# A convolution and expert layer on one core: both convolution halves ahead of the logits, the last images' gathers at other steps, seven places for weights, bias added per image

**Trace summary.** How to read it: one execution, slowest core, us unless ns; L and a number is a source line. 1 busy time by engine, 2 the same in 40 slices (tenths; PEclk the granted TensorE clock), 3 DMA queues, 4 the chain that set the end, 5 groups by cost and what they waited for, 6 DMA issues and landing times.

```text
span 2941.4 us, 57488 instructions
## 1 busy us (share of the span) xinstructions
PE 2163.1 (74%) x16934; PEld 1844.8 (63%) x16934; DVE 2218.5 (75%) x8368; ACT 1601.7 (54%) x4490; POOL 1802.4 (61%) x5638
## 2 busy tenths in 40 slices
PE   7888888988888888898988889865453454544445
PEld 6777777777777777777777777743233444434445
DVE  6889999999999999999999999976332435434332
ACT  6777777777777777777777777622221122212212
POOL 5666777777777777777777777776503443324410
PEclk9999999999999999999999999987676767767767
DMA  4444444444444444444444444343569999999999
GB/s 152 144 142 134 148 132 151 140 142 148 133 151 135 146 144 137 151 135 147 143 138 149 135 149 138 136 136 108 180 210 366 380 401 379 403 393 383 400 390 410
DMA packets 211528, 605.99 MB, mean 206 GB/s; under 512 B 20240, under 2 KB 22608, under 8 KB 178320
## 3 DMA queue, kind: packets, MB, share of 16 engines
q1 hardware_dynamic: 181520, 442.90, 43.4%
q10 hardware_dynamic: 17408, 134.22, 11.1%
q0 software_dynamic: 12288, 25.19, 2.7%
HBM read 324.31 MB, written 277.94 MB: 205 GB/s over the span
## 4 chain that ended last, share of the span: by engine, by line
DVE 30%; DMA 21%; PE 19%; POOL 13%; ACT 9%; issue 7%; SPq 1%; DVEq 0%; POOLq 0%; ACTq 0%
DVE Y L629 8%; DMA Y<-row_scratch 7%; DVE st L636 6%; PE bank L888 6%; POOL z L374 6%; DVE st L621 6%; DMA out_dram<-Y 5%; PE bank L858 4%; ACT bank L496 3%; DVE cidx L653 3%; DVE cand L651 2%; DMA tok_scratch<-G,RU_all 2%; PE bank L850 2%; ACT zT L487 2%; DMA tok_scratch<-Y,RU_all 2%
## 5 line engine op out<-in xcount | busy, mean ns | idle before, releaser
L374 POOL TENSOR_SCALAR z<-Y,pr 128x128 f32<-128x128 f32 x2048 | 728.4, 375 | 26.5 <-POOL pr L367 0.2
L487 ACT ACTIVATE zT<-Y,pr 128x128 f32<-128x128 f32 x1984 | 653.6, 393 | 13.7 <-POOL pr L367 13.4
L629 DVE SCALAR_TENSOR_TENSOR Y<-bank,pr,Y 128x128 f32<-128x128 f32 x2048 | 572.2, 342 | 98.0 <-PE bank L850 93.1
L471 ACT ACTIVATE x2c<-bank 128x512 f32<-128x512 f32 x512 | 300.3, 587 | 478.7 <-PE bank L858 478.7
L1001 PE MATMUL bank<-ident,X 128*128 128x128 f32 x2048 | 297.3, 315 | 352.5 <-DVE Y L831 130.3
L850 PE MATMUL bank<-BT,X 128*128 128x128 f32 x4096 | 544.1, 277 | 0.3 <-DVE Y L629 0.3
L880 PE MATMUL bank<-zT 128*128 128x128 f32 x4096 | 505.8, 276 | 18.6 <-ACT zT L487 18.6
L1001 PEld LDWEIGHTS bank<-ident,X 128*128 128x128 f32 x2048 | 280.0, 166 | 369.9 <-DVE Y L831 134.0
L850 PEld LDWEIGHTS bank<-BT,X 128*128 128x128 f32 x4096 | 503.0, 194 | 0.7 <-DVE Y L629 0.5
L880 PEld LDWEIGHTS bank<-zT 128*128 128x128 f32 x4096 | 479.0, 192 | 25.9 <-ACT zT L487 25.8
L888 PE MATMUL bank<-x2c,gwT 128*64 128x512 f32 x1024 | 285.9, 630 | 267.7 <-ACT bank L496 266.6
(11 more groups left out here) (130 smaller groups left out, 2499.9 us busy)
## 6 DMA issues: line engine op xcount, KB each, us to landing
X<-in_x_dram SPq DMA_DIRECT2D x256, 512.0 KB, 4.2
tok_scratch<-Y SPq DMA_DIRECT2D x256, 512.0 KB, 4.0
X<-tok_scratch SPq DMA_DIRECT2D x64, 2048.0 KB, 17.7
out_dram<-Y ACTq DMA_DIRECT2D x64, 2048.0 KB, 12.3
X<-in_L_ffn_weight_dram SPq DMA_DIRECT2D x32, 1024.0 KB, 11.3
Y<-row_scratch SPq DMA_DIRECT2D x32, 128.0 KB, 28.4
G<-tok_scratch,RU_all POOLq DMA_INDIRECT x176, 2.6
eout_scratch<-Y SPq DMA_DIRECT2D x16, 64.0 KB, 8.2
```

The costliest lines, as they stand in the source:

```text
L374: ins = pool.tensor_scalar(z2[:, (2 * a + h) % 3, i % 4, :], Y[:, a % RY, i, :], pr[:, a % RP, 8 + i:9 + i], 1.0, ALU.mult, ALU.mult)
L487: ins = act.activation(zT[:, w % 2, 4 * h + i, :], Y[:, w % RY, 4 * h + i, :], ACT.Copy, scale=pr[:, t % RP, 4 * h + i:4 * h + i + 1])
L629: ins = dve.scalar_tensor_tensor(tile, bank[h][:, (i % 4) * 128:(i % 4 + 1) * 128], pr[:, (a - 18) % RP, i:i + 1], tile, ALU.mult, ALU.add)
```

**Old kernel.**

| | before |
|---|---|
| time, median of 3 runs | 2936.44 us (2934.73 to 2937.09) |
| profiled execution, its own time | 2943.3 us |
| its span | 2941.4 us |
| VectorE / TensorE / GpSimd / ScalarE busy | 2218.5 / 2163.1 / 1802.4 / 1601.7 us |
| the same in the main loop, 150 to 2000 us (1850 us) | 1726.1 / 1595.9 / 1392.8 / 1297.9 us |
| DMA engines' busy share, 150 to 2000 us | 0.44 |
| DMA engines' busy share, 2500 to 2941 us (write-back) | 0.98, 397 GB/s |
| granted TensorE clock, 150 to 2000 / 2500 to 2941 us | 0.99 / 0.72 |

**Computes.**

```python
# x: (B=16, C=128, 128, 128); conv w: (128, 128); E=64 experts, H=512, O=128, K=8
# layer norm over channels, then a "convolution" through the Gram matrix
xf   = ln_c(x).reshape(B, C, N)
gram = einsum('bcn,bdn->bcd', xf, xf) / N
x    = x + einsum('oc,bcn->bon', w, einsum('bcd,bdn->bcn', gram, xf))
# tokens: every expert picks its K best of the 16,384 tokens of each image
t      = to_tokens(x);  tn = ln_t(t)
probs  = softmax(tn @ gate_w.T + gate_b, axis=tokens)
topv, topi = top_k(probs, K)                     # per image and expert
pooled = einsum('bked,bke->bed', tn[topi], topv) # weighted sum of the K picked rows
h      = gelu(concat(pooled, 1) @ weight1)       # per expert, 128+1 -> 512
out    = concat(h, 1) @ weight2                  # per expert, 512+1 -> 128; the last row is the bias
t[topi] += out * topv                            # scatter-add into the picked rows
```

**Change tried.** On TensorE the convolution's two halves of a chunk stand next to each other ahead of the logits (all chunks but the first of an image). The gathers, statistics, weighing and sums of the last three images get steps of their own (`fetched_at`, `taken_at`, `turned_at`); for the last image the row numbers are handed over in pairs and each pair is gathered as soon as it is there, and the loop ends at step 270 instead of 287. Expert weights have seven places instead of five; the two new ones are loaded when the loop's buffers are free. The experts' output bias is no longer added to all images in one pass that ScalarE then copies out image by image; VectorE adds it per image into the patch's operand.

```diff
...
-LAST = NCH - NG + TURN
+LATE_FETCH = {B - 3: NCH - NG, B - 2: NCH - 7}
+LATE_TAKEN = {B - 3: NCH - 11, B - 2: NCH - 2, B - 1: NCH + 11}
+LATE_TURN = {B - 3: NCH - 8, B - 2: NCH + 1, B - 1: NCH + 14}
+LAST = NCH + 14
...
+NS = 7
...
-        W1 = [Xf[:, s * 4096:s * 4096 + 2048].rearrange("p (e h) -> p e h", e=EQ) for s in range(NW)]
-        W2 = [Xf[:, s * 4096 + 2048:s * 4096 + 4096].rearrange("p (e a o) -> p e a o", e=EQ, a=HC) for s in range(NW)]
+        Wf = [Xf[:, s * 4096:(s + 1) * 4096] for s in (1, 2, 3, 4, 0)] + [Yf[:, s * 4096:(s + 1) * 4096] for s in range(NS - NW)]
+        W1 = [w[:, 0:2048].rearrange("p (e h) -> p e h", e=EQ) for w in Wf]
+        W2 = [w[:, 2048:4096].rearrange("p (e a o) -> p e a o", e=EQ, a=HC) for w in Wf]
...
+        last_gathered = [sem(f"last_gathered{q}") for q in range(K // 2)]
...
+        def fetched_at(b, k):
+
+            if b == B - 1:
+                return NCH + 6 + k // 2
+            return LATE_FETCH[b] + k // 2 if b in LATE_FETCH else b * NG + FETCH + k
+
+        def taken_at(b):
+
+            return LATE_TAKEN.get(b, b * NG + TAKEN)
+
+        def turned_at(b):
+
+            return LATE_TURN.get(b, b * NG + TURN)
...
-                s = (g + 1) % NW
+                s = g % NS
...
-                if b is not None:
+                if b is not None and b < B - 1:
...
+            for g in range(NW, NS):
+                load_w(g)
+            sp.wait_ge(rows_ready, B + 3)
+            sp.dma_start(rowd[B - 1], R_all[:, B - 1, :]).then_inc(rows_stored, 16)
...
-                if g + NW < NQ:
+                if g + NS < NQ:
                     sp.wait_ge(down_done, g + 1)
-                    load_w(g + NW)
+                    load_w(g + NS)
...
+                if b == B - 1:
+                    pool.wait_ge(rows_ready, B + k // 2)
...
+                                        ).then_inc(gathered if b < B - 1 else last_gathered[k // 2], 16)
...
-                b = at(t, TAKEN + 1)
-                if b is not None:
-                    weights(b)
-                for part in range(4):
-                    b = at(t, TAKEN + 1 + part)
-                    if b is not None:
-                        weigh(b, part)
-                for k in range(K):
-                    b = at(t, FETCH + k)
-                    if b is not None:
-                        gather(b, k)
+                for b in range(B):
+                    if t == taken_at(b) + 1:
+                        weights(b)
+                    for part in range(4):
+                        if t == taken_at(b) + 1 + (part if b < B - 3 else part // 2 if b < B - 1 else 0):
+                            weigh(b, part)
+                    for k in range(K):
+                        if t == fetched_at(b, k):
+                            gather(b, k)
...
-            def ob_copies(b):
-
-                act.wait_ge(patch_done, b)
-                if b == 0:
-                    act.wait_ge(o2_ready, 1)
-                    act.wait_ge(ob_zero, 1)
-                for h in range(2):
-                    part = slice(h * E, (h + 1) * E)
-                    ins = act.activation(Ob[h][part, :], O2[part, b, :], ACT.Copy)
-                ins.then_inc(ob_ready, 1)
-
-            ob_copies(0)
-            ob_copies(1)
             for b in range(B):
-                if b + 2 < B:
-                    ob_copies(b + 2)
...
+                if b == B - 1:
+                    dve.tensor_copy(RU_all[:, b, k0:k0 + 2], R_all[:, b, k0:k0 + 2]).then_inc(rows_ready, 1)
...
-                    dve.wait_ge(gathered, 128 * (b + 1))
-                    for k in range(K):
-                        ins = dve.bn_stats(st[:, t % 2, 16 + k, :], G[:, k, :])
+                for b in range(B):
+                    if t == taken_at(b):
+                        for k in range(K):
+                            if b == B - 1 and k % 2 == 0:
+                                dve.wait_ge(last_gathered[k // 2], 32)
+                            elif k == 0:
+                                dve.wait_ge(gathered, 128 * (b + 1))
+                            ins = dve.bn_stats(st[:, t % 2, 16 + k, :], G[:, k, :])
...
+            def expert_rows(b):
+
+                dve.wait_ge(patch_done, b)
+                for h in range(2):
+                    part = slice(h * E, (h + 1) * E)
+                    ins = dve.tensor_tensor(Ob[h][part, :], O2[part, b, :], W2b[part, :], ALU.add)
+                ins.then_inc(ob_ready, 1)
+
             dve.wait_ge(o2_loaded, 32)
-            dve.tensor_tensor(O2, O2, W2b.unsqueeze(1).to_broadcast([128, B, O]), ALU.add).then_inc(o2_ready, 1)
+            dve.wait_ge(ob_zero, 1)
+            expert_rows(0)
             patch_add(0)
+            expert_rows(1)
             patch_add(1)
+            expert_rows(2)
             for b in range(B):
                 if b + 2 < B:
                     patch_add(b + 2)
+                if b + 3 < B:
+                    expert_rows(b + 3)
...
+                pe.wait_ge(pooled_ready, b)
...
                 if has_after(t) and not late:
                     conv(t, 0)
+                    conv(t, 1)
                 if has_after(t - 3):
                     logits(t - 3)
...
-                if has_after(t) and not late:
-                    conv(t, 1)
...
```

More of the change, by code:

```diff
@@ L170, in build @@
         pooled_ready = sem("pooled_ready")
-        w_loaded = [sem(f"w_loaded{s}") for s in range(NW)]
+        w_loaded = [sem(f"w_loaded{s}") for s in range(NS)]
         b_loaded = sem("b_loaded")
@@ L177, in build @@
         o_stored = [sem(f"o_stored{s}") for s in range(2)]
-        o2_loaded, o2_ready = sem("o2_loaded"), sem("o2_ready")
+        o2_loaded = sem("o2_loaded")
         rb_loaded = [sem(f"rb_loaded{s}") for s in range(2)]
@@ L205, in is_gather_chain @@
         def is_gather_chain(t):
-            return t >= TAKEN and (t - TAKEN) % NG == 0 and (t - TAKEN) // NG < B
+            return any(t == taken_at(b) for b in range(B))
+        def fetched_at(b, k):
[6 more added lines that the diff above has]
+            return LATE_TURN.get(b, b * NG + TURN)
         def at(t, offset):
@@ L385, in gather @@
                                         in_offset=bass.IndirectOffsetOnAxis(ap=RU_all[:, b, k:k + 1], axis=0)
-                                        ).then_inc(gathered, 16)
+                                        ).then_inc(gathered if b < B - 1 else last_gathered[k // 2], 16)
             def weights(b):
@@ L538, in _ @@
                                    ).then_inc(gram_copied, 1)
-                b = at(t, TURN)
-                if b is not None:
-                    copy_pooled(b)
+                for b in range(B):
+                    if t == turned_at(b):
+                        copy_pooled(b)
             act.preload_act_table_set("gelu_and_others")
@@ L686, in pick @@
                                                     accum_out=R_all[:, b, k:k + 1]))
+                if b == B - 1:
+                    dve.tensor_copy(RU_all[:, b, k0:k0 + 2], R_all[:, b, k0:k0 + 2]).then_inc(rows_ready, 1)
             def choose_rows(b):
-                dve.tensor_copy(RU_all[:, b, :], R_all[:, b, :]).then_inc(rows_ready, 1)
+                if b < B - 1:
+                    dve.tensor_copy(RU_all[:, b, :], R_all[:, b, :]).then_inc(rows_ready, 1)
                 dve.wait_ge(e16_ready, b + 1)
@@ L730, in _ @@
                     ins = stats_x2(t, 1)
-                b = at(t, TAKEN)
-                if b is not None:
-                    dve.wait_ge(gathered, 128 * (b + 1))
-                    for k in range(K):
-                        ins = dve.bn_stats(st[:, t % 2, 16 + k, :], G[:, k, :])
+                for b in range(B):
+                    if t == taken_at(b):
[5 more added lines that the diff above has]
+                            ins = dve.bn_stats(st[:, t % 2, 16 + k, :], G[:, k, :])
                 if ins is not None:
@@ L743, in _ @@
                         part(b)
-                b = at(t, TAKEN + 2)
-                if b is not None:
-                    weigh_means(b)
+                for b in range(B):
+                    if t == taken_at(b) + 2:
+                        weigh_means(b)
             for s in range(RY):
@@ L930, in _ @@
                     gram_tiles(v, 1)
-                b = at(t, TURN)
-                if b is not None:
-                    pool_rows(b)
+                for b in range(B):
+                    if t == turned_at(b):
+                        pool_rows(b)
             pe.wait_ge(b_loaded, 48)
@@ L943, in up @@
             def up(g):
-                s = (g + 1) % NW
-                pe.wait_ge(w_loaded[s], 32 * (g // NW + 1))
+                s = g % NS
+                pe.wait_ge(w_loaded[s], 32 * (g // NS + 1))
                 pe.wait_ge(h_copied, pos0(g - 1))
```

**Forecast.** The prediction took a ring through half 1 to bound part of the loop, VectorE or GpSimd's series the rest, DMA the write-back. Loop 45, gathers 10, experts 12 and bias 3 sum to 70 us saved: 2866 us, range 2830 to 2903.

**After the run.** Run time stayed within half a per cent, down by 0.26%.

| | before | after |
|---|---|---|
| time, median (range) | 2935.75 us (2932.43 to 2937.09), 8 runs | 2926.24 us (2922.07 to 2934.79), 8 runs |
| ratio | | 0.9974, 95% interval 0.9965 to 0.9983 |
| profiled execution, its own time / span | 2943.3 / 2941.4 us | 2922.1 / 2920.3 us |
| VectorE / TensorE busy, 150 to 2000 us | 1726.1 / 1595.9 us | 1725.8 / 1643.8 us |
| last chunk's maximum (start) | 2044.0 us | 2055.4 us |

Faster by 9.5 us, where 70 were forecast.

The account below looks back on a forecast made before the run.

Parts of the forecast that it names:

- VectorE's waits for the convolution's second half: Main loop: with half 1 ahead of the logits inside TensorE's wait, 45 us of about 80 us of waits are won.
- maximum, exponential, logits, half 1, sum: Main loop: VectorE's 87 waits for a half, 76.2 us, lie on this ring; half 1 ahead of the logits opens it.
- the other chunks: Main loop, outside the ring's waits: VectorE itself or GpSimd's own series sets the pace, so 45 of about 80 us count.
- The last two images: Behind the last maximum: weighted rows end 18 us earlier, near 2074; GpSimd takes back up to 10; net 10 us.
- The experts: Expert weights: with seven places 9 of 16 groups load behind the start instead of 11, at 6.1 us each; saves 12 us.
- The bias: Ahead of the first patch: the 2.3 us bias pass goes, with the copy behind it; saves 3 us.
- The feared loss: Main loop: unhidden half 1 delays logits and transposes 1.06 us in 11 of 16 chunks, 187 us less 70: 3053 us; slower 0.04.

**Why the prediction was wrong.**

**The step that failed: VectorE's waits for the convolution's second half (half 1) were taken for lost time.** The prediction put 45 us of a forecast of 70 on them: half 1 would run inside TensorE's wait ahead of the logits, and VectorE, 93% busy, would no longer wait. With that reordering alone, and nothing else changed, the kernel took 2936.86 us against 2936.21 (ratio 0.9992 to 1.0011): nothing. The main cause is that no wait for a convolution stood on the chain that sets the loop's pace. In the chunks in which VectorE waits, that chain is a ring without a convolution: GpSimd's root (the inverse square root of the second norm's variance, refined from a seed), half 0 of z (the tokens scaled by it), negated maximum of the logits, ScalarE's exponential, TensorE's logits and transposes, ScalarE's copies and seed, back to the root. One turn takes 7.55 to 7.57 us, one chunk, before and after. TensorE's and VectorE's gaps were slack of that ring. When one was closed another opened: VectorE waited 90.9 us before (76.2 for the convolution, 14.7 for logits) and 86.0 after (28.6 and 57.4); TensorE waited 146.4 us less for the exponential and 98.9 us more for ScalarE's copies ahead of the Gram matmuls, and in the same 1850 us it did 12,514 matmuls before and 12,518 after.

**That a ring sets the pace was shown by shortening it.** With only the negated maximum moved ahead of half 0 of z, GpSimd's work unchanged, the kernel before fell by 24.5 us to 2911.75 (ratio 0.9912) and the changed one to 2893.16. The prediction had named a ring, but the wrong one (maximum, exponential, logits, half 1, sum). The same move shortens that ring too, so it is the reordering without effect that rules it out. Its members were seen to wait, and that was taken for proof; the sum of its durations was not set against the chunk's period of 7.56 us, and the gaps of some 0.8 us were not followed to who was late first. When the true ring was shortened, an image of 16 chunks got 1.48 us shorter in the old order and 1.42 in the new one, so half 1 was not next in line either.

**On the other chunks it was right.** The prediction said that elsewhere VectorE itself or GpSimd's own series sets the pace. Before the change the chain of waits runs for 73 of an image's 123 us through VectorE's own work, in the chunks in which it also picks an image's best rows; these chunks have no convolution wait to win. With the negated maximum moved ahead they stay at 7.51 us, while those without a gather fall to 7.24.

**The last two images: net 10 forecast, 7.3 in the trace.** From the last maximum to the weighted rows' last matmul 44.1 us became 25.4, so 18.7 were gained where 18 were forecast; but the last maximum came 11.4 us later, where up to 10 were granted, because image 14's gathers moved from behind the loop into GpSimd's last chunks (8.78 us for a chunk with two gathers). Not foreseen was a stall of 6.6 us ahead of the second of these gathers, whose cause is open. Without it the loss would have been some 5 us (estimated from 11.4 less 6.3, as 0.3 us stand ahead of such a gather elsewhere), so it is partly luck that 11.4 stands near the granted 10.

**The experts: 12 forecast, 7.6 in the trace (85.9 to 78.3 us).** With two places more for weights, two groups fewer are loaded inside the stage. The term was over-sized because it took the stage to end with the weights. TensorE had waited 25.3 us for weights and now waits for none; instead the stores of the experts' outputs are the limit. They are 64 KB each, land 7.8 to 12.6 us after issue on the chain of waits as long as weight loads are under way, and 1.5 us after issue once these are done; they leave from two places only, and VectorE waited 20.5 us for these, where before it did not wait for them at all. The Trainium skill (Trainium Kernel Development and Optimization, Key Constraints) says that DMAs of all queues run on the same 16 DMA engines and interleave. Here stores and weight loads leave from one queue, SyncE's, and 12.6 against 1.5 us fits such sharing; no run here shows another queue. What more places for outputs would give was not tried.

**The bias: 3 forecast, 2.5 in the trace.** From the load of the experts' outputs to the first patch matmul 10.1 us (2179.26 to 2189.33) became 7.6.

**The end in all:** 17.4 us at the first patch matmul, of 25 forecast for gathers, weights and bias together. Timed without the new order of the halves, these parts of the change gave 14.5 us (2921.72 against 2936.21), so the whole of the measured gain is theirs; with the new order the gain was 9.5. Whether the order costs some of the 5 us between is open: the two intervals, 0.9933 to 0.9966 and 0.9965 to 0.9983, just touch, and the order alone cost nothing.

**The feared loss did not come.** Half 1 ahead of the logits was to cost up to 187 us in the 11 chunks of 16 where no wait hides it; alone it cost nothing. The wait that hides it is TensorE's ahead of the logits, and that stood in 214 of some 245 chunks (1850 us at 7.56), not in 5 of 16; with the reordering alone TensorE still waited there 211 times, 98.9 us in all, so the logits were seldom pushed back.

**What to carry to other kernels.**

A wait of a busy engine is only worth its length if the engine that ends it is not itself waiting for the same turn of a ring. Before pricing a wait in a pipelined loop, follow the chain from one instruction to the same instruction one step later, see that its durations add up to the period, and ask whether the change takes something out of that chain; here 1.4 us of z in front of a 0.2 us negation was in it, and the convolution wasn't. The Trainium skill (Perfetto Trace Analysis, Optimization Strategy) advises to find the gaps of the most contended engine and make what ends them start sooner; VectorE was that engine, its convolution gaps shrank from 76.2 to 28.6 us, and the time did not move, so in a loop like this one the gaps have to be followed around the ring first.

**What the runs showed of the hardware.**

- A store of 64 KB took 12.6 us to land while loads of 1 MB were queued on the same engine's queue and 1.5 us without them; VectorE then waited 20.5 us for one of the two places that the stores leave from.
- In the changed kernel GpSimd stood 6.6 us ahead of the second gather of image 14, behind no wait that the profile shows. It stood there 3.9 us with the old order of the halves and 7.4 us with the negated maximum moved ahead. In the first and the last of these two weight loads of 1 MB had been issued some 4 to 5 us before the stall began; with the old order they were issued only inside it. Its cause stays open.
